# Head token's row sums by one-column matmuls, and the MLP weights' low halves on VectorE

### What is the reference?

```python
def _L3_cond_ref(hidden_states, type_label, wi, wo, swi, swo, g1, g2):
    ...
    def _dense(x, wi_, wo_):
        return jax.nn.relu(x @ wi_) @ wo_
    x = hidden_states                         # (4, 1024, 512); F = 2048
    s0 = _dense(x, swi[0], swo[0])
    s1 = _dense(x, swi[1], swo[1])
    wi_sel = wi[type_label]
    wo_sel = wo[type_label]
    h = jax.nn.relu(jnp.einsum('bsd,bdf->bsf', x, wi_sel))
    eo = jnp.einsum('bsf,bfd->bsd', h, wo_sel)
    gate_in = jnp.concatenate([eo[:, 0], s0[:, 0], s1[:, 0]], axis=-1)
    w = jax.nn.softmax(jax.nn.relu(gate_in @ g1) @ g2, axis=-1)
    w = w[:, :, None, None]
    return eo * w[:, 0] + s0 * w[:, 1] + s1 * w[:, 2]
```

### Which lines change?

The split, the matmuls with a matrix of ones, the diagonal read-out and the special case of the last unit go. All row sums are now done by `over_partitions`, four one-column fp32 matmuls that leave one number per partition and column; `sum_block` gives each sum its own four columns of the bank. The rows of the first product get a second buffer (`x_prefix[:, 3]`, which held the diagonals). The low halves of the MLP weights from the second unit's second tile on are computed by VectorE, between its other work, where GpSimd did them; GpSimd keeps the indirect loads of the picked weights.

```diff
--- before.py
+++ after.py
@@ -216,11 +216,10 @@
     std, rstd = misc[:, 0, :], misc[:, 1, :]
 
     bg_hi, bg_parts, ones_rows = co_lo[0:2, 0, 0:E], co_hi[0:2, 0, 0:E], co_hi[0:2, 1, 0:P]
-    head_in, head_out, gate_sum = x_prefix[:, 0, 0:512], x_prefix[:, 1, 0:512], x_prefix[:, 2, 0:512]
-    on_diagonal = x_prefix[:, 3, 0:512]
-    sum_hi, sum_lo = x1_hi[:, 0, 0:512], x1_lo[:, 0, 0:512]
-
-    ones, ones_r, identity = sb("ones", [P, P]), sb("ones_r", [P, P], F32R), sb("identity", [P, P])
+    head_in = (x_prefix[:, 0, 0:512], x_prefix[:, 3, 0:512])
+    head_out, gate_sum = x_prefix[:, 1, 0:512], x_prefix[:, 2, 0:512]
+
+    ones, identity = sb("ones", [P, P]), sb("identity", [P, P])
     half, eps, unread = sb("half", [P, 1]), sb("eps", [P, 1]), sb("unread", [P, 8])
     alpha_tmp, alpha = sb("alpha_tmp", [P, 1 + D]), sb("alpha", [P, 1 + D])
     blend_max, blend_sum = sb("blend_max", [P, K]), sb("blend_sum", [P, K])
@@ -261,6 +260,7 @@
     xp_loaded = [sem(f"xp_loaded{k}") for k in range(K)]
     raw_loaded = [sem(f"raw_loaded{n}") for n in range(RAW_SLOTS)]
     w_hi_done, w_lo_done, w_lo_first = sem("w_hi_done"), sem("w_lo_done"), sem("w_lo_first")
+    mlp_w_lo_done = sem("mlp_w_lo_done")
     act_setup, dve_setup, rows_counted = sem("act_setup"), sem("dve_setup"), sem("rows_counted")
     rows_ready = sem("rows_ready")
     step, act_step = sem("dve_step"), sem("act_step")
@@ -290,9 +290,8 @@
     x3_done, x3_hi_done, x3_lo_done = sem("x3_done"), sem("x3_hi_done"), sem("x3_lo_done")
     hidden, h_hi_done, h_lo_done = sem("hidden"), sem("h_hi_done"), sem("h_lo_done")
     y_group, acc_done = sem("y_group"), sem("acc_done")
-    head_in_done, head_h = sem("head_in_done"), sem("head_h")
-    head_out_done, head_y = sem("head_out_done"), sem("head_y")
-    sum_split, sum_done, sum_read = sem("sum_split"), sem("sum_done"), sem("sum_read")
+    head_in_done, head_out_done = sem("head_in_done"), sem("head_out_done")
+    sum_done, sum_read = sem("sum_done"), sem("sum_read")
     gate_sum_done, hid_done, partial_done, logits_done = sem("gate_sum_done"), sem("hid_done"), sem("partial_done"), sem("logits_done")
     shifted_done, exps_done = sem("shifted_done"), sem("exps_done")
     out_ready, out_stored = sem("out_ready"), sem("out_stored")
@@ -311,11 +310,15 @@
     X3_AT = {what: n + 1 for n, what in enumerate((p, k) for p, i in LAP_ORDER for k in CHUNKS_OF[i])}
 
     SUMS = []
-    for u in range(UNITS - 1):
+    for u in range(UNITS):
         SUMS.append(("in", u))
         if u % QUARTERS == QUARTERS - 1:
             SUMS.append(("out", u // QUARTERS))
     SUM_AT = {what: n + 1 for n, what in enumerate(SUMS)}
+
+    def sum_block(what):
+        at = K * (SUM_AT[what] % 4)
+        return psum[:, HEAD_BANK, at:at + K]
     HALVES_AT = {(h, j): h * K + j + 1 for h in range(2) for j in range(K)}
     ALL_HALVES = 2 * K
     OUT_PARTS = [(j, slice(0, NT)) for j in range(K - 1)] + [(K - 1, c) for c in OUT_HALF]
@@ -356,7 +359,10 @@
         elif n == WGC:
             engine.wait_ge(wgc_lo_done, K)
         else:
-            engine.wait_ge(w_lo_done, n + 1 - SOMA)
+            if n < wo_tile(1):
+                engine.wait_ge(w_lo_done, n + 1 - SOMA)
+            else:
+                engine.wait_ge(mlp_w_lo_done, n + 1 - wo_tile(1))
 
     def wait_raw_free(engine, r):
 
@@ -807,9 +813,6 @@
                 neighbours(*n)
         weight_lo(wi_tile(1))
         for u in range(1, UNITS):
-            weight_lo(wo_tile(u))
-            if u + 1 < UNITS:
-                weight_lo(wi_tile(u + 1))
             for n in (wo_tile(u + 1), wi_tile(u + 2)):
                 if n < TILES and picked(n):
                     gather(n)
@@ -846,7 +849,6 @@
         dve.wait_ge(bg_loaded, 16)
         dve.wait_ge(dve_setup, 1)
         dve.tensor_copy(ones_rows, ones[0:2, :])
-        dve.tensor_copy(ones_r[:, :], ones[:, :])
 
         chain(dve.tensor_copy(bg_hi, bg_rows))
         settled()
@@ -1181,6 +1183,10 @@
             dve.scalar_tensor_tensor(out=h_lo[u % 2][:, c, OWN], in0=psum[:, hidden_bank(u, c), :], scalar=0.0,
                                      in1=f(h_hi[u % 2][:, c, OWN]), op0=ALU.max, op1=ALU.subtract).then_inc(h_lo_done, 1)
 
+        def weight_lo(n):
+            dve.wait_ge(w_hi_done, n + 1 - SOMA)
+            dve.tensor_tensor(w(n)[1][:], raw_of(n)[:], f(w(n)[0][:]), ALU.subtract).then_inc(mlp_w_lo_done, 1)
+
         def add_rows(dst, rows_of, scalars, chunks, first, end=None):
 
             for k in chunks:
@@ -1199,48 +1205,31 @@
 
             if chunks[0] == 0:
                 wait_raw(dve, wi_tile(u))
-                if u:
-                    dve.wait_ge(sum_split, SUM_AT["in", u - 1])
-            add_rows(head_in, raw_of(wi_tile(u)), lambda k: x3[:, k, HEAD0:HEAD0 + 1], chunks, True,
+                if u > 1:
+                    dve.wait_ge(sum_done, SUM_AT["in", u - 2])
+            add_rows(head_in[u % 2], raw_of(wi_tile(u)), lambda k: x3[:, k, HEAD0:HEAD0 + 1], chunks, True,
                      head_in_done)
-
-        def split_sum(what, src):
-
-            n = SUM_AT[what]
-            if n > 1:
-                dve.wait_ge(sum_done, n - 1)
-            chain(dve.tensor_copy(sum_hi, src))
-            settled()
-            dve.tensor_tensor(sum_lo, src, f(sum_hi), ALU.subtract).then_inc(sum_split, 1)
-
-        def spread_sum(what, dst):
-
-            n = SUM_AT[what]
-            dve.wait_ge(sum_done, n)
-            diagonals = on_diagonal.rearrange("p (i n) -> p i n", n=P)
-            dve.tensor_tensor(diagonals, psum[:, HEAD_BANK, :].rearrange("p (i n) -> p i n", n=P),
-                              identity[:, :].unsqueeze(1).to_broadcast([P, K, P]), ALU.mult).then_inc(sum_read, 1)
-            dve.wait_ge(sum_read, n)
-            chain(dve.tensor_reduce(dst, diagonals, AX_X, ALU.add))
-            settled()
 
         def head_second(u):
             m, q = divmod(u, QUARTERS)
-            if u < UNITS - 1:
-                spread_sum(("in", u), hid_h[:, :])
-                chain(dve.tensor_scalar(hid_h[:, :], hid_h[:, :], 0.0, None, ALU.max))
-            else:
-                dve.wait_ge(head_h, 1)
-                chain(dve.tensor_scalar(hid_h[:, :], psum[:, HEAD_BANK, 0:FC], 0.0, None, ALU.max))
-            settled()
+            dve.wait_ge(sum_done, SUM_AT["in", u])
+            dve.tensor_scalar(hid_h[:, :], sum_block(("in", u)), 0.0, None, ALU.max).then_inc(sum_read, 1)
+            dve.wait_ge(sum_read, SUM_AT["in", u])
             wait_raw(dve, wo_tile(u))
             if q:
                 dve.wait_ge(head_out_done, u)
+            elif m:
+                dve.wait_ge(sum_done, SUM_AT["out", m - 1])
             add_rows(head_out, raw_of(wo_tile(u)), lambda c: hid_h[:, c:c + 1], range(FC), q == 0, head_out_done)
 
+        def head_output(m):
+
+            dve.wait_ge(sum_done, SUM_AT["out", m])
+            dve.tensor_copy(head_e[:, :], sum_block(("out", m))).then_inc(sum_read, 1)
+
         def head_gate(m):
 
-            settled()
+            dve.wait_ge(sum_read, SUM_AT["out", m])
             wait_raw(dve, ("g1", m))
             if m:
                 dve.wait_ge(gate_sum_done, m)
@@ -1268,8 +1257,6 @@
 
 
         head_first(0, range(K))
-        dve.wait_ge(head_in_done, 1)
-        split_sum(("in", 0), head_in)
         for c in range(FC):
             hidden_lo(0, c)
         for u in range(1, UNITS):
@@ -1281,20 +1268,16 @@
             hidden_lo(u, 1)
             head_first(u, (2, 3))
             hidden_lo(u, 2)
-            if q == 0:
-                spread_sum(("out", m - 1), head_e[:, :])
-            if u < UNITS - 1:
-                dve.wait_ge(head_in_done, u + 1)
-                split_sum(("in", u), head_in)
+            if m and q == 0:
+                head_output(m - 1)
+            weight_lo(wo_tile(u))
             hidden_lo(u, 3)
+            if u + 1 < UNITS:
+                weight_lo(wi_tile(u + 1))
             if m and q == 1:
                 head_gate(m - 1)
             head_second(u)
-            if q == QUARTERS - 1 and u < UNITS - 1:
-                dve.wait_ge(head_out_done, u + 1)
-                split_sum(("out", m), head_out)
-        dve.wait_ge(head_y, 1)
-        chain(dve.tensor_copy(head_e[:, :], psum[:, HEAD_BANK, 16:16 + K]))
+        head_output(MLPS - 1)
         head_gate(MLPS - 1)
         weights_of_sum()
 
@@ -1612,21 +1595,12 @@
 
         def head_sum(what):
 
+            kind, at = what
             n = SUM_AT[what]
-            pe.wait_ge(sum_split, n)
+            pe.wait_ge(*((head_in_done, at + 1) if kind == "in" else (head_out_done, (at + 1) * QUARTERS)))
             if n > 1:
                 pe.wait_ge(sum_read, n - 1)
-            pe.matmul(psum[:, HEAD_BANK, :], ones_r[:, :], sum_hi, start=True, stop=False)
-            pe.matmul(psum[:, HEAD_BANK, :], ones_r[:, :], sum_lo, start=False, stop=True).then_inc(sum_done, 1)
-
-        def last_head_hidden():
```

(15 more changed lines are left out.)

### What did one profiled run look like?

How to read it: one execution, slowest core, us unless ns; L and a number is a source line. 1 busy time by engine, 2 the same in 40 slices (tenths; PEclk the granted TensorE clock), 3 DMA queues, 4 the chain that set the end, 5 groups by cost and what they waited for, 6 DMA issues and landing times.

```text
span 478.8 us, 4991 instructions; the slowest of 8 cores (466.6 to 478.9 us)
## 1 busy us (share of the span) xinstructions
PE 416.2 (87%) x1960; PEld 346.1 (72%) x1960; DVE 367.0 (77%) x462; ACT 150.3 (31%) x212; POOL 202.9 (42%) x91
## 2 busy tenths in 40 slices
PE   7859999555899269959898989998989899979997
PEld 6647888545899268848686868886868688857886
DVE  5999859999269279983959695799596958994647
ACT  4553542321667312403132232322221423130400
POOL 3914356777317720431607070707081706380300
PEclk9996999877789869979999999999999999998999
DMA  7960201004000002222222222252204222224002
GB/s 189 316 229 2 88 13 77 1 1 137 40 1 3 22 23 88 89 88 92 84 88 88 89 88 89 88 172 92 88 5 171 88 89 88 88 89 175 1 0 88
DMA packets 8798, 40.02 MB, mean 84 GB/s; under 512 B 1226, under 2 KB 2118, under 8 KB 4680
## 3 DMA queue, kind: packets, MB, share of 16 engines
q1 hardware_dynamic: 7448, 30.27, 18.8%
q0 software_dynamic: 1328, 9.44, 5.5%
HBM read 38.13 MB, written 1.05 MB: 82 GB/s over the span
## 4 chain that ended last, share of the span: by engine, by line
PE 46%; DVE 38%; DMA 6%; ACT 4%; issue 4%; POOL 1%; SPq 1%; DVEq 0%; ACTq 0%; POOLq 0%
PE psum L152 14%; PE psum L153 13%; PE psum L154 13%; DVE a_lo L1214 7%; DVE a_hi L1212 6%; DVE x_prefix L1191 4%; DMA temporal<-x 3%; DVE x_prefix L1041 3%; DVE trace L1041 2%; DVE temporal L873 1%; DMA raw<-in_wg 1%; DVE w_lo L879 1%; DVE a_lo L1181 1%; DMA raw<-in_wi,row_at 1%; DVE last_state L1045 1%
## 5 line engine op out<-in xcount | busy, mean ns | idle before, releaser
L152 PE MATMUL psum<-a_hi,w_hi 128*128 128x512 f32 (+4 forms) x572 | 216.1, 378 | 37.2 <-DVE a_lo L1152 13.5
L153 PE MATMUL psum<-a_lo,w_hi 128*128 128x512 f32 (+4 forms) x572 | 214.7, 375 | 0.0
L154 PE MATMUL psum<-a_hi,w_lo 128*128 128x512 f32 (+4 forms) x572 | 213.5, 373 | 0.0
L701 POOL TENSOR_TENSOR w_lo<-raw,w_hi 128x2048 fp32r<-128x2048 f32 (+2 forms) x29 | 133.2, 4601 | 162.6 <-ACT w_hi L476 150.9
L152 PEld LDWEIGHTS psum<-a_hi,w_hi 128*128 128x128 f32 x572 | 114.8, 201 | 58.1 <-issue 13.1
L154 PEld LDWEIGHTS psum<-a_hi,w_lo 128*128 128x128 f32 x572 | 114.7, 200 | 18.2
L153 PEld LDWEIGHTS psum<-a_lo,w_hi 128*128 128x128 f32 x572 | 114.6, 200 | 17.9
L680 ACT ACTIVATE a_hi<-psum 128x512 fp32r<-128x512 f32 x48 | 28.3, 598 | 155.6 <-PE psum L154 155.6
L1181 DVE SCALAR_TENSOR_TENSOR a_lo<-psum,a_hi 128x512 fp32r<-128x512 f32 x48 | 32.8, 688 | 54.5 <-ACT a_hi L680 54.4
L476 ACT ACTIVATE w_hi<-raw 128x2048 fp32r<-128x2048 f32 x27 | 51.5, 1909 | 19.7 <-DMA raw<-in_swi 9.6
L1212 DVE CAST a_hi<-x_prefix 128x512 fp32r<-128x512 f32 x13 | 37.8, 2906 | 0.2
(11 more groups left out here) (208 smaller groups left out, 418.5 us busy)
## 6 DMA issues: line engine op xcount, KB each, us to landing
raw<-in_swi SPq DMA_DIRECT2D x8, 1024.0 KB, 5.0
raw<-in_swo SPq DMA_DIRECT2D x8, 1024.0 KB, 5.0
raw<-in_g SPq DMA_DIRECT2D x3, 1024.0 KB, 4.9
x_prefix<-in_xp SPq DMA_DIRECT2D x4, 256.0 KB, 7.1
raw<-in_wg SPq DMA_DIRECT2D x4, 256.0 KB, 7.8
raw<-in_wg SPq DMA_DIRECT2D x1, 1024.0 KB, 11.9
x<-in_xo SPq DMA_DIRECT2D x1, 1024.0 KB, 14.3
trace<-in_xt SPq DMA_DIRECT2D x1, 1024.0 KB, 16.5
```

The source lines that it names most:

```text
L152: pe.matmul(out, w_hi, x_hi, start=start, stop=False)
L153: pe.matmul(out, w_hi, x_lo, start=False, stop=False)
L154: return pe.matmul(out, w_lo, x_hi, start=False, stop=stop)
L701: ins = pool.tensor_tensor(w(n)[1][:, chunks], raw_of(n)[:, chunks], f(w(n)[0][:, chunks]), ALU.subtract)
```

### How fast was the old version?

| what | before |
|---|---|
| measured time, median of 3 runs | 485.43 us (483.55 to 487.19) |
| span of the profiled execution, slowest core (no. 3) | 478.9 us |
| spans of the 8 cores | 466.6 to 478.9 us |
| TensorE matmul busy in the span | 416.2 us (87%) |
| VectorE busy | 367.0 us (77%) |
| GpSimd busy | 202.9 us (42%), of it 133.2 us in the low halves of weights |
| stretch 205 to 210 us: TensorE, granted clock | 5 matmuls begun, 0.97 |
| stretch 210 to 215 us: TensorE, granted clock | 15 matmuls begun, 0.69 |
| stretch 430 to 435 us: TensorE, granted clock | 7 matmuls begun, 0.66 |
| stretch 435 to 440 us: TensorE, granted clock | 23 matmuls begun, 1.00 |
| VectorE busy in stretches of 20 us, 220 to 440 us | 13.4 to 18.2 us |

### What happened to the run time?

The edit saved 4.1% of the run time.

The changed kernel takes 465.04 us (463.33 to 465.50) against 484.97 us (483.55 to 487.19, four runs) for the kernel before: a ratio of 0.959, with a 95% interval of 0.954 to 0.963.

A forecast was written before the change was run, and what follows sets the result against it. It took TensorE to bound the last MLP stage: -17.2 (waits) - 2 (clock) + 4.6 (one-column sums) = -14.6 us, so 485.4 - 14.6 = 470.8 us. It predicted 471 us, range 466 to 477.

The forecast's parts named there:

- The main cause: Last MLP stage: TensorE waits for VectorE's second half of a split, late because GpSimd writes a weight tile's low half; 17.2 us.
- one cure: Last MLP stage: dropping the split and ending GpSimd's computing take away both sides of TensorE's wait; -14.6 us in all.
- the size of the waits: Ahead of the head token's row sums: TensorE waited eight times for VectorE, 17.2 us in all on the core shown.
- the lower clock behind them: After the longest waits in the last MLP stage the granted clock fell to 0.69 and 0.66, costing some 2 us more.
- The cost of the one-column sums: On TensorE: 0.81 us per one-column group against 0.46 us per old pair; thirteen sums, 13 x 0.35 = 4.6 us added.
- the 2.8 us estimated: On VectorE: each of two 2,048-column subtractions taken over per unit lasts at most 2.8 us, four times 0.69 us.
- the 14 to 17 us: Last MLP stage, before the change: VectorE was busy 14 to 17 us per 20 us, so it stays under TensorE.
- The outcome feared: In-order VectorE delays low halves; TensorE waits 2 us or more per unit, ending near 492 us; slower by over 1%: 0.02.

### Why was the prediction too small, and where it was right?

**The main cause is as forecast.** The kernel became faster because waits of TensorE went away. TensorE bounds the last stage, and what it lost there, 22.0 us on the slowest core of the profile, was lost ahead of the head token's row sums. It waited for VectorE to split the rows, and the split's instructions were held while GpSimd subtracted a weight tile. Three runs show it. With the low halves alone moved to VectorE the kernel took 458.65 us; with GpSimd keeping the low halves and only the row sums made one-column matmuls 465.27 us; with nothing moved but GpSimd's instructions cut in four, 460.39 us; the kernel before took 482.81 us beside them. Each of the three removes the wait in its own way, and each brings TensorE's stage from 287.5 us on the slowest core of the profile to between 265.5 and 271.1 us (267.2 us with the pieces). The hold is in the timeline of the kernel before. On GpSimd:

```profile
307.38 4.62 POOL L701 TENSOR_TENSOR w_lo<-raw,w_hi 128x2048 fp32r<-128x2048 f32 x1 [2.60 <-ACT w_hi L476]
```

and on VectorE at the same time, again before:

```profile
307.81 0.69 DVE L1181 SCALAR_TENSOR_TENSOR a_lo<-psum,a_hi 128x512 fp32r<-128x512 f32 x1 [2.02 <-ACT a_hi L680]
308.42 3.86 DVE L1188 TENSOR_SCALAR x_prefix<-raw,head_e 128x512 f32<-128x512 f32 x1
```

The first instruction reads one input from PSUM and is not held. The second works from SBUF to SBUF; it takes 0.48 us elsewhere, and here it ends at 312.28 us, just after GpSimd at 312.00 us. The Trainium skill, "SBUF — State Buffer", section "Who interferes with whom", says that the two engines share a pair of ports under an exclusive lock. A VectorE instruction in a two-port mode, or one with two inputs in SBUF while GpSimd's instruction reads SBUF, contends, and in the first case whoever issues first keeps the pair for its whole instruction; a VectorE instruction with at most one SBUF input outside those modes does not contend. The trace agrees (3.86 us held, 0.69 us not). So does the run with GpSimd's instructions cut in four: there the split's two instructions took 1.45 and 1.67 us, where the kernel before has pairs of 3.52 and 4.97 us. One cast of that run took 5.80 us, held over an indirect load's issue and four pieces; why it got no turn between the pieces is not shown.

**Either part would have done; together they overlap.** The prediction added the parts up as one cure, which was right, but it did not say that the sums' new form alone or the low halves' new place alone removes the whole wait. With both, one is spare. The spare one-column sums have a price on TensorE, given below.

**The step that failed: the size of the waits.** The prediction took off 17.2 us of waits and 2 us for the lower clock behind them, read from one core of one execution. The stage of that core is 287.5 us before and 265.5 us with the low halves alone moved, so the waits had cost 22.0 us, not 19.2. The rows of the kernel before show where the rest was. TensorE's timeline around one of the two long waits:

```profile
210.25 0.80 PE L1619 MATMUL psum<-a_hi,ones_r 128*128 128x512 f32 x1 [4.31 <-DVE a_lo L1214]
210.84 0.63 PE L1620 MATMUL psum<-a_lo,ones_r 128*128 128x512 f32 x1
211.27 0.63 PE L152 MATMUL psum<-a_hi,w_hi 128*128 128x512 f32 x1
211.69 0.63 PE L153 MATMUL psum<-a_lo,w_hi 128*128 128x512 f32 x1
212.12 0.63 PE L154 MATMUL psum<-a_hi,w_lo 128*128 128x512 f32 x1
212.55 0.63 PE L152 MATMUL psum<-a_hi,w_hi 128*128 128x512 f32 x1
212.97 0.46 PE L153 MATMUL psum<-a_lo,w_hi 128*128 128x512 f32 x1
213.27 0.39 PE L154 MATMUL psum<-a_hi,w_lo 128*128 128x512 f32 x1
```

After 4.31 us of waiting the matmuls start 0.43 us apart instead of 0.23, until 213.27 us; the granted clock from 210.3 to 213.2 us is 0.52, which is the 1.2 GHz level instead of 2.4 GHz. From 210.25 to 213.27 us seven matmuls take 3.02 us where 7 x 0.23 = 1.6 us is normal: 1.4 us lost. The seven matmuls behind the other long wait (3.70 us) take 3.02 us too, so the two cost 2.8 us. Behind a short wait the pair of matmuls with ones took 0.57 us (236.07 to 236.64 us) instead of 0.46, 0.1 us more, and there are six of these. And the view of waits counts from a matmul's modelled end, which lies 0.16 us behind the moment at which the next one would have started (0.39 - 0.23). The sum is 17.2 + 8 x 0.16 + 2.8 + 6 x 0.1 = 21.9 us, against 22.0 us measured.

**The cost of the one-column sums, +4.6 us, was a little low.** The prediction set a group of one-column matmuls at 0.81 us against 0.46 us for the old pair. A group does take 0.81 us, but the product behind it starts its successor 0.08 us late. With that the price is 0.81 + 0.08 - 0.46 = 0.43 us a sum, and 13 x 0.43 = 5.6 us. The stages with and without them, low halves on VectorE in both, differ by 271.1 - 265.5 = 5.6 us. The net effect on the slowest core's stage is -22.0 + 5.6 = -16.4 us, where -14.6 was forecast.

**The larger part of the miss: one execution stood for all.** The prediction subtracted the waits of one execution from the median time. The device time of a run is some 2.2 us above its slowest core's span (465.5 us for 463.3 us after). The profiled execution of the kernel before, with 478.9 us, thus took about 481.1 us, some 4 us below the median of 485.0 us from which the 14.6 us were subtracted. With the changed kernel's profiled execution 0.5 us above its median, the three parts are 15.6 us in the spans (16.4 us of the stage, less a start 0.7 us later on that core), 3.9 us and 0.5 us: 20.0 us, against 19.9 us measured. That the kernel before has longer waits in its other executions is likely, since in six of its seven executions beside the experiments the slowest core shows a clock of 0.929 to 0.932, where it was 0.936 in the profiled one. It isn't shown, as those executions have no trace. What is shown is the spread: within one profile the stage took 277.0 to 289.3 us over the cores before, and 271.1 us on all of them after, where TensorE has no wait left.

**The rest held.** VectorE needed 2.28 us for a 2,048-column subtraction, under the 2.8 us estimated from four times 0.69 us. Its busy time in stretches of 20 us fell to 8.5 to 16.0 us, and no low half came late. (Before it was 13.4 to 18.2 us, not the 14 to 17 us that the prediction says.) The outcome feared, a kernel slowed by TensorE waiting for low halves that VectorE does in order, did not occur: the list of waits has none of them.

### What carries over to other kernels?

- Where VectorE is late only while GpSimd works, look at which of its instructions are long at those times and which of them another engine waits for. Cutting GpSimd's instruction in four, with no work moved, gave 22 us of the 24 us that the best of these kernels gained.
- When a change cures one wait in two ways, time each alone. Here moving the low halves alone gave a kernel 6.4 us faster than both parts together.
- Where a kernel has waits that vary by core and execution, one execution's waits are a poor measure of the gain. The work that the bounding engine will have left, at its pace without waits, is a steadier base: here the stage without waits agreed within 0.02 us between cores.

### What was not expected of the hardware?

- Four GpSimd subtractions of 512 columns took 5.03 us where VectorE got no turn between them, and one of 2,048 columns 4.62 us: 9% more of GpSimd's time. With VectorE's turns between the pieces it was 10.86 / 2 = 5.4 us a tile.
- A VectorE cast that met GpSimd's issue of an indirect load was then held through all four pieces behind it (5.80 us, once on every core), while elsewhere VectorE got in after one piece.
- A wait of TensorE of 3.7 or 4.3 us was followed by some 3 us at the lower clock (granted 0.52 from 210.3 to 213.2 us, 0.51 from 432 to 435 us). The kernel's waits of 1.5 us were not: the granted clock behind one is 1.00 from 236.1 us on, and the matmuls start 0.23 us apart again after the first two.
- With no wait in it, the stage of 1,100 matmuls took the same time within 0.02 us on all eight cores of the kernel after: 271.09 to 271.11 us.
